# One transfer of 16 KB rows for each chunk of gate and up weights, in place of two of 8 KB rows

## Chip, cores and metric

The kernel runs on the 8 cores of one Trainium2 chip. Every core works on its own 2048 of the 16384 rows and has its own copy of the weights; the cores exchange nothing. The metric is the device time of the slowest core, in microseconds (us).

## What is computed

Input `x` is 4 x 4096 x 2048 in float32. Both sublayers sit between layer norms:

```python
x = x + _layernorm(attn(_layernorm(x)))
x = x + _layernorm(ffn(_layernorm(x)))

# attn: einsum('bes,st->bet', x, Wr + Wc) + bias, with decayed upper triangles:
#   Wr[i, j] = w0[i] * dv0 ** (j - i),  Wc[i, j] = w1[j] * dv1 ** (j - i)  for j >= i
# ffn:
h = silu(einsum('bsh,hi->bsi', x, w_gate)) * einsum('bsh,hi->bsi', x, w_up)
h_sparse = _sparsify_2to4(h)      # of each 4 neighbours the 2 largest by magnitude stay
out = einsum('bsi,ih->bsh', h_sparse, w_down)   # H = 2048, I = 8192
```

## The kernel before

**Attention.** A product with the decayed triangles is two running sums, so it is done on VectorE with scans (lines 711 and 717) over 16 tiles of 128 rows. ScalarE does the norms and writes the normed tile `vst`, TensorE (PE) transposes it (line 610) and ScalarE copies it into `vT` (line 966). The first four tiles come before any product; the other twelve are spread between the slots of the next part. GpSimd (the POOL queue) loads the constants `w0b`, `w1b` and `bb` and then begins on the weights; SP's queue loads `x` into `xt` and stores `y` (`xt` to `yd`).

**Gate and up.** Rows are taken in four groups of 512 (g), the 8192 inner columns in 16 spans (sp) of 512. A unit is one pair (g, sp); `BLOCKS` gives the order of the 64 units: group 0 with spans 0 to 4, groups 0 and 1 with 5 to 9, groups 1 to 3 with 0 to 4, groups 2 and 3 with 5 to 9, all four with 10 to 15. A unit has four slots (r = 0 to 3), and each slot uses one chunk: 128 columns of gate and 128 of up, for all 2048 inputs, which is 128 rows of 4096 float32 elements in `gu`, 2 MB, and is converted to bf16 on its way into `wpk`, 1 MB. A slot is 32 matmuls of 128x512 (lines 632 and 635). A loaded chunk serves as many units as its block has groups: 1, 2, 3, 2 and 4 in the five blocks. There are 104 loads in all (`NL`).

**Loading of chunks.** GpSimd walks through the loads in order. `load_w(n)` (line 553) takes buffer `BUF[n]`, of nine at first and of six later, waits until PE has finished the last slot that used its old chunk (`s_gu` at `LAST[PREV[n]] + 1`), and issues two transfers of half a row each, which both raise `d_wg[BUF[n]]` by 16. PE waits at the start of a slot for `landed(n)` (line 622), which is 32 for each load that this buffer has had. Loads 2 to 8 wait for steps of attention as well (line 566). While the 104 loads go out, GpSimd does nothing else; after them it loads `yb` and stores `out`.

**Behind a slot.** ScalarE makes silu of the gate half into `sg` (line 997), VectorE multiplies it with the up half into `h` (line 786) and, once per unit, applies the 2:4 mask (lines 790 to 810). PE waits before a slot for `s_silu` and `s_h` of three slots earlier. SP's queue stores each unit's `h` to `hsd` (`store_h`, line 416).

**Down.** The last product is a 2 x 2 block scheme with seven products (M1 to M7) in place of eight, twice, for two pairs of row groups. Its inputs are prepared during the gate and up part:
- weights: `load_wf` (SP, line 422) brings 2 MB of `wd` in rows of 16 KB into `wf`, VectorE makes the sums (`sum_w`, line 747), ScalarE casts two parts, and ScalarE's own queue stores seven parts to `wdc` (line 981) in rows of 2 KB. `load_wf(k)` waits first for the store of k - 2 (line 427, `d_ws`). This happens 32 times from unit 16 on.
- hidden values: for each of 16 items (`A_ITEMS`, mostly three units apart) `load_aw` (SP, line 431) waits for the stores of the item before and loads two times 1 MB of `hsd` in rows of 4 KB; VectorE makes five sums (`sum_a`, lines 764 to 771), in its order ahead of the product of the same slot; `store_aw` (SP, line 443) stores 2.5 MB to `hcd` in rows of 4 KB.

All of SP's transfers are issued in one order written out by hand (lines 494 to 533): a wait of `load_wf` or `load_aw` holds back the stores and loads behind it. The products (line 662) then take `pb` from `wdc` and `pa` from `hcd` or `hsd`, each with five buffers, and VectorE and ScalarE combine, norm and add.

The transfers of SP's queue are queue 1 in the profile, those of ScalarE queue 10, those of GpSimd queue 0; all run on the core's 16 DMA engines.

Of the kernel before, what the change touches and what calls it, by code (L numbers as in the profile page):

```python
# [22 lines left out]
KT = D // 128  # L23
# [26 lines left out]
BUF = [n if n < NWP + NE else (n - NWP - NE) % NWP for n in range(NL)]  # L50
# [2 lines left out]

def landed(n):

    return 32 * sum(BUF[m] == BUF[n] for m in range(n + 1))

# [92 lines left out]
def x_buf(i):  # L152

    return i if i < 4 else (i - 4) % 3
# [54 lines left out]
def hs_stored(q, sems, u):  # L209

    for b in range(3):
        q.wait_ge(sems[b], 16 * ((u - b) // 3 + 1))


def build_core():
    nc = bass.Bass("TRN2", target_bir_lowering=False)
    x_d = nc.dram_tensor("x", [R, D], F32, kind="ExternalInput").ap()
    gu_d = nc.dram_tensor("gu", [NCH, 128, KT * 256], F32, kind="ExternalInput").ap()
# [14 lines left out]
    with st:  # L233
# [33 lines left out]
        def AA(name, cols, dt, off):  # L267
            return nc.alloc_sbuf_tensor_at(name, [128, cols], dt, offset=off).ap()
# [13 lines left out]
        wpk = [AA(f"wpk{i}", KT * 256, BF16,  # L282
                  R3 + 8192 * i if i < NWP else R2_ + 32768 + 8192 * (i - NWP))
               for i in range(NWP + NE)]
# [39 lines left out]
        def sem(name):  # L324
            return st.enter_context(nc.semaphore(name))
# [8 lines left out]
        d_wg = [sem(f"d_wg{i}") for i in range(NWP + NE)]  # L334
# [59 lines left out]
        def _(y):  # L394
# [36 lines left out]
            def load_aw(n):  # L431

                _, P, m = A_ITEMS[n]
                if n:
                    y.wait_ge(d_as, 48 * n)
                hs_stored(y, d_hs, a_ready(n))
                for a in range(2):
                    y.dma_start(out=aw[:, 8 * G * a:8 * G * (a + 1)]
                                .rearrange("p (s c) -> p s c", s=2),
                                in_=hs_d[2 * P + a, 2 * m:2 * m + 2, :, :]  # L440
                                .rearrange("s p c -> p s c")).then_inc(d_aw, 16)

            def store_aw(n):
                _, P, m = A_ITEMS[n]
                y.wait_ge(s_aw, 4 * n + 4)
                y.dma_start(out=hc_d[P, 0:3, m, :, :].rearrange("j p c -> p j c"),
                            in_=aw[:, 0:12 * G].rearrange("p (j c) -> p j c", j=3)
                            ).then_inc(d_as, 16)
                y.dma_start(out=hc_d[P, 3, m, :, :],
                            in_=aw[:, 16 * G:20 * G]).then_inc(d_as, 16)  # L450
                y.dma_start(out=hc_d[P, 4, m, :, :], in_=ax[:, :]).then_inc(d_as, 16)
# [91 lines left out]
        @block.gpsimd  # L543
        def _(p):
            p.dma_start(out=w0b[:, :], in_=w0b_d[:, :]).then_inc(d_c0, 16)
            p.wait_ge(d_x[0], 16)
            p.dma_start(out=w1b[:, :], in_=w1b_d[:, :]).then_inc(d_cg, 16)
            p.dma_start(out=bb[:, :], in_=bb_d[:, :]).then_inc(d_cg, 16)
            for i in range(1, 4):
                p.wait_ge(d_x[i], 16)  # L550
            HB = KT * 128

            def load_w(n):

                c = LOADS[n]
                if PREV[n] >= 0:
                    p.wait_ge(s_gu, LAST[PREV[n]] + 1)
                for q in range(2):
                    p.dma_start(out=wpk[BUF[n]][:, q * HB:(q + 1) * HB],  # L559
                                in_=gu_d[c, :, q * HB:(q + 1) * HB]  # L560
                                ).then_inc(d_wg[BUF[n]], 16)

            for m in range(NL):
                if 2 <= m < NWP + NE:

                    p.wait_ge(s_att, 3 * (m - 1))
                load_w(m)

            def load_y(i):
                if i == 0:  # L570
                    p.wait_ge(s_gu, NSLOT)
                    hs_stored(p, d_hs, NU - 1)
                    for b in range(4):
                        p.wait_ge(d_y[b], 16 * sum(x_buf(j) == b for j in range(NT)))
                b = i % 2 if i < NT - 2 else i - NT + 4
                if b >= 2:
                    p.wait_ge(s_z, 8 * (NP * PRODS - 1))
                elif i >= 2:
                    p.wait_ge(s_o, 3 * (i - 1))
                p.dma_start(out=yb[b][:, :],  # L580
                            in_=y_d[i * 128:i * 128 + 128, :]).then_inc(d_yb[b], 16)

            load_y(0)
            load_y(1)
            for i in range(NT):
                t = i % 4
                p.wait_ge(s_oa, 2 * (i + 1))
                if i < NT - 1:
                    for c in range(2):
                        p.dma_start(out=out_d[i * 128:i * 128 + 128, c * HD:(c + 1) * HD],  # L590
                                    in_=C[i // 8][i // 4 % 2, c][t][:, :]
                                    ).then_inc(d_o[t], 16)
                if i + 2 < NT - 2:
                    load_y(i + 2)
                if i == NT - 5:
                    load_y(NT - 2)
                    load_y(NT - 1)

        @block.tensor
        def _(t):  # L600
# [13 lines left out]
            for u in range(NU):  # L614
                g, sp = UNITS[u]
                for r in range(4):
                    q = 4 * u + r
                    for i, _ in TEN[q]:
                        transposes(i)
                    n = load_of(u, r)  # L620
                    wp = wpk[BUF[n]]
                    t.wait_ge(d_wg[BUF[n]], landed(n))
                    if r == 0:
                        t.wait_ge(s_vcp, 8 * g + 7)
                    if q >= 3:
                        t.wait_ge(s_silu, q - 2)
                        t.wait_ge(s_h, q - 2)
                    for k in range(KT):
                        if r == 0 and k == 8:
                            t.wait_ge(s_vcp, 8 * (g + 1))  # L630
                        mv = vT[:, (g * KT + k) * G:(g * KT + k) * G + G]
                        t.matmul(gp[q % 3], wp[:, 256 * k:256 * k + 128], mv,  # L632
                                 start=(k == 0), stop=(k == KT - 1),
                                 skip_group_check=True)
                        mm = t.matmul(pp[q % 3], wp[:, 256 * k + 128:256 * k + 256], mv,  # L635
                                      start=(k == 0), stop=(k == KT - 1),
                                      skip_group_check=True)
                    mm.then_inc(s_gu, 1)
# [433 lines left out]
```

## Time and profile before

| | us |
|---|---|
| median of 3 runs | 2811.02 |
| lowest and highest of the 3 | 2725.66, 3231.7 |
| the profiled execution | 2719.84 |
| its span on the slowest core (core 6) | 2718.3 |
| spans of the eight cores | 2707.4 to 2718.3 |

The profile shows one execution on the slowest core. PE is TensorE, PEld its weight loads, DVE VectorE, ACT ScalarE, POOL GpSimd, SP SyncE; SPq is SP's queue. "us to landing" is from the issue of a transfer to its arrival. The share of a DMA queue is the time of its packets as a part of the time of 16 engines, so the packets' mean time is the share times 16 times the stretch over their number. Shares of several queues can add up to a little over 100%.

### The profile page before, as it was taken

Reading aid. Unit: us, or ns where it says so; the run is one execution under the profiler, and the core shown is the slowest. Engines: PE = TensorE matmul, PEld = TensorE weight load, DVE = VectorE, ACT = ScalarE, POOL = GpSimd, SP = SyncE. Lnnn points to the kernel's source line nnn. Section 1 sums busy time; section 2 is a strip of 40 time slices with the busy share of each in tenths; the row PEclk is TensorE's granted clock in tenths of the full one; section 3 lists DMA queues with packets and bytes.
Section 4 is the critical chain, followed back from the end, with each engine's and each line's share of the span. In section 5 each row is a group of like instructions: output and inputs, shape, how many; then the busy total and the mean of one; then the engine's idle time right before and its main releaser. Section 6 shows DMA issues by size and latency. Waiting matters only on the chain.

```text
span 2718.3 us, 30881 instructions; the slowest of 8 cores (2707.4 to 2718.3 us)
## 1 busy us (share of the span) xinstructions
PE 2556.0 (94%) x11793; PEld 1169.8 (43%) x12032; DVE 1289.3 (47%) x1394; ACT 633.8 (23%) x860; POOL 136.2 (5%) x261
## 2 busy tenths in 40 slices
PE   0499999999999999899999999999989999999998
PEld 0244444444444444344444444444434444444443
DVE  7999889354555444545465454554200124200135
ACT  5787776211111111111111111111000001200003
POOL 1011000000000000000000000000000000000001
PEclk9999999999999999999999999999999999999999
DMA  9899767669999999999997887966798668985566
GB/s 196 166 187 201 180 140 135 149 150 231 219 233 222 223 214 227 220 228 214 237 227 163 221 203 209 230 174 183 239 303 292 229 226 283 330 296 230 232 232 217
DMA packets 128496, 590.84 MB, mean 217 GB/s; under 512 B 10208, under 2 KB 10208, under 8 KB 110944
## 3 DMA queue, kind: packets, MB, share of 16 engines
q1 hardware_dynamic: 62160, 386.98, 43.0%
q0 software_dynamic: 37008, 143.15, 32.2%
q10 hardware_dynamic: 29184, 58.72, 9.4%
q8 instruction: 98, 1.61, 0.3%
q14 instruction: 46, 0.38, 0.1%
HBM read 531.67 MB, written 167.77 MB: 257 GB/s over the span
## 4 chain that ended last, share of the span: by engine, by line
PE 78%; DMA 15%; DVE 4%; issue 2%; ACT 1%; SPq 0%; POOL 0%; DVEq 0%; ACTq 0%; POOLq 0%
PE ps L635 28%; PE ps L632 26%; PE ps L662 24%; DMA aw<-hsd 7%; DMA hcd<-ax 5%; DMA yb<-yd 1%; DMA pa<-hcd 1%; DMA bb_s<-bb 1%; DMA out<-ch 1%; DVE S L717 0%; PE ps L610 0%; DMA xt<-x 0%; DVE S L724 0%; DVE S L728 0%; DVE xt L741 0%
## 5 line engine op out<-in xcount | busy, mean ns | idle before, releaser
L635 PE MATMUL ps<-vT,wpk 128*128 128x512 bf16 x4096 | 1555.8, 380 | 9.7 <-ACT vT L966 0.8
L632 PE MATMUL ps<-vT,wpk 128*128 128x512 bf16 x3929 | 1493.3, 380 | 16.8 <-DVE h L786 16.8
L662 PE MATMUL ps<-pb,pa 128*128 128x512 bf16 x3512 | 773.3, 380 | 18.6 <-DMA pa<-hcd 11.7
L632 PEld LDWEIGHTS ps<-vT,wpk 128*128 128x128 bf16 x4096 | 400.8, 98 | 503.3 <-issue 22.6
L635 PEld LDWEIGHTS ps<-vT,wpk 128*128 128x128 bf16 x4096 | 401.1, 98 | 483.2 <-issue 3.4
L662 PEld LDWEIGHTS ps<-pb,pa 128*128 128x128 bf16 x3584 | 351.0, 98 | 440.7 <-issue 19.7
L786 DVE TENSOR_TENSOR h<-sg,ps 128x512 bf16<-128x512 f32 x256 | 175.1, 685 | 650.5 <-ACT sg L997 646.3
L997 ACT ACTIVATE sg<-ps 128x512 f32<-128x512 f32 x256 | 152.4, 596 | 1237.1 <-PE ps L635 1200.4
L818 DVE TENSOR_TENSOR ch<-ch,ps 128x512 f32<-128x512 f32 x64 | 43.8, 684 | 398.3 <-ACT ch L1026 225.6
L559 POOL DMA_DIRECT2D wpk<-gu x208 | 110.0, 534 | 1668.8 <-PE ps L635 1595.2
L1026 ACT COPY ch<-ps 128x512 f32<-128x512 f32 x64 | 36.8, 588 | 366.5 <-PE ps L662 366.5
L610 PE MATMUL ps<-eye_s,vst 128*128 128x128 bf16 x256 | 20.1, 242 | 105.7 <-ACT vst L952 105.7
L810 DVE TENSOR_TENSOR h<-h,habs 128x2048 bf16<-128x2048 bf16 x64 | 78.4, 1225 | 7.0 <-DVE habs L807 0.5
L807 DVE TENSOR_TENSOR habs<-habs,t 128x2048 bf16<-128x2048 bf16 x64 | 78.4, 1225 | 6.7
L846 DVE SCALAR_TENSOR_TENSOR ch<-ch,rz,yb 128x1024 f32<-128x1024 f32 x32 | 39.6, 1280 | 71.7 <-DMA yb<-yd 71.7
L711 DVE TENSOR_TENSOR_SCAN S<-dvc,S 128x2048 f32<-128x2048 f32 x16 | 70.8, 4424 | 1.3
L717 DVE TENSOR_TENSOR_SCAN S<-dvc,u 128x2048 f32<-128x2048 f32 x16 | 70.7, 4418 | 0.2
L764 DVE TENSOR_TENSOR aw<-aw 128x2048 bf16<-128x2048 bf16 x16 | 19.5, 1221 | 100.1 <-DMA aw<-hsd 100.1
L610 PEld LDWEIGHTS ps<-eye_s,vst 128*128 128x128 bf16 x256 | 18.2, 109 | 109.2 <-issue 106.4
L820 DVE TENSOR_TENSOR ch<-ch,ps 128x512 f32<-128x512 f32 x32 | 21.9, 684 | 88.5 <-ACT ch L1026 88.5
L1013 ACT ACTIVATE ch<-ch,nbz 128x1024 f32<-128x1024 f32 x32 | 36.7, 1148 | 98.9 <-DVE ch L846 98.1
L590 POOL DMA_DIRECT2D out<-ch x30 | 15.8, 532 | 757.2 <-ACT ch L1013 755.4
(68 smaller groups left out, 1163.9 us busy)
## 6 DMA issues: line engine op xcount, KB each, us to landing
pb<-wdc SPq DMA_DIRECT2D x56, 2048.0 KB, 10.6
wpk<-gu POOLq DMA_DIRECT2D x208, 512.0 KB, 18.3
wf<-wd SPq DMA_DIRECT2D x32, 2048.0 KB, 19.8
wdc<-wo ACTq DMA_DIRECT2D x32, 1792.0 KB, 35.5
pa<-hcd SPq DMA_DIRECT2D x40, 1024.0 KB, 12.6
hsd<-h SPq DMA_DIRECT2D x64, 512.0 KB, 13.5
aw<-hsd SPq DMA_DIRECT2D x32, 1024.0 KB, 21.0
hcd<-aw SPq DMA_DIRECT2D x16, 1536.0 KB, 25.0
```

What stands on the lines that cost most here:

```text
L559: p.dma_start(out=wpk[BUF[n]][:, q * HB:(q + 1) * HB], in_=gu_d[c, :, q * HB:(q + 1) * HB]).then_inc(d_wg[BUF[n]], 16)
L632: t.matmul(gp[q % 3], wp[:, 256 * k:256 * k + 128], mv, start=(k == 0), stop=(k == KT - 1), skip_group_check=True)
L635: mm = t.matmul(pp[q % 3], wp[:, 256 * k + 128:256 * k + 256], mv, start=(k == 0), stop=(k == KT - 1), skip_group_check=True)
L662: mm = t.matmul(bank[i], pa[n % NPB][:, c * G + rt * 128:c * G + rt * 128 + 128], pb[n % NPB][:, c * HD + q * 512:c * HD + q * 512 + 512], ...
L711: v.tensor_tensor_scan(S0[:, :], dvc[:, 0:1].broadcast_to([128, D]), S0[:, :], 0.0, ALU.mult, ALU.add).then_inc(s_att, 1)
L717: v.tensor_tensor_scan(S1[:, :], dvc[:, 1:2].broadcast_to([128, D]), u_[:, :], 0.0, ALU.mult, ALU.add).then_inc(s_att, 1)
L786: v.tensor_tensor(hb[:, r * G:(r + 1) * G], sg[q % 2][:, :], pp[q % 3], ALU.mult).then_inc(s_h, 1)
L807: v.tensor_tensor(h3, h3, t1[:, :].unsqueeze(1).broadcast_to([128, 4, G]), ALU.is_ge).then_inc(s_msk, 1)
L810: v.tensor_tensor(hb[:, :], hb[:, :], habs[:, :], ALU.mult).then_inc(s_hs, 1)
L818: v.tensor_tensor(c, c, bank[i], ALU.add).then_inc(s_za, 1)
L846: v.scalar_tensor_tensor(zc, zc, rz[:, i:i + 1], yb[yi][:, c * HD:(c + 1) * HD], ALU.mult, ALU.add).then_inc(s_o, 1)
L997: s.activation(sg[q % 2][:, :], gp[q % 3], AF.Silu).then_inc(s_silu, 1)
```

## The change

Each chunk is loaded by one transfer of whole rows, 4096 float32 elements read and 4096 bf16 elements written. The semaphore of a buffer then rises by 16 for a load and not by 32, and `landed` follows. The order of the loads, their waits and their buffers stay as they are.

```diff
@@ -53,7 +53,7 @@
 def landed(n):
-    return 32 * sum(BUF[m] == BUF[n] for m in range(n + 1))
+    return 16 * sum(BUF[m] == BUF[n] for m in range(n + 1))
@@ -548,17 +548,13 @@
             for i in range(1, 4):
                 p.wait_ge(d_x[i], 16)
-            HB = KT * 128
-
             def load_w(n):
                 c = LOADS[n]
                 if PREV[n] >= 0:
                     p.wait_ge(s_gu, LAST[PREV[n]] + 1)
-                for q in range(2):
-                    p.dma_start(out=wpk[BUF[n]][:, q * HB:(q + 1) * HB],
-                                in_=gu_d[c, :, q * HB:(q + 1) * HB]
-                                ).then_inc(d_wg[BUF[n]], 16)
+                p.dma_start(out=wpk[BUF[n]][:, :],
+                            in_=gu_d[c, :, :]).then_inc(d_wg[BUF[n]], 16)
```

## Rows read from the trace of the kernel before

**Rows 1.** The page, head and first part: span, busy time and instructions of each engine
```profile
span 2718.3 us, 30881 instructions; the slowest of 8 cores (2707.4 to 2718.3 us)
...
PE 2556.0 (94%) x11793; PEld 1169.8 (43%) x12032; DVE 1289.3 (47%) x1394; ACT 633.8 (23%) x860; POOL 136.2 (5%) x261
```

**Rows 2.** Instructions on tile wpk: ns min/median/max, first and last start; who waited; landings
```profile
L635 PE MATMUL ps<-vT,wpk x4096: 377/379/632, 113.9 to 1914.6; 128*128 128x512 bf16 x196
...
L559 POOL DMA_DIRECT2D wpk<-gu x208: 527/534/762, 26.4 to 1791.8; - x104
...
  POOL wpk L559: 1595.2, 95
...
DMA to landing us min/median/max: 5.1/18.3/50.8
```

**Rows 3.** Waits of PE over the whole span: us in total, times, longest
```profile
PE ps L610 <- ACT vst L952: 105.7, 4, 50.9
PE ps L632 <- DVE h L786: 16.8, 3, 10.3
PE ps L662 <- DMA pa<-hcd: 11.7, 1, 11.7
```

**Rows 4.** By stretches: length; PE, PEld, DVE, ACT, POOL busy; PEclk, DMA share, GB/s
```profile
955.00:1240.00 285.00, 271.93 (x1229) 122.95 (x1253) 140.71 (x169) 37.47 (x53) 20.55 (x39) 0.98 1.03 223
```

**Rows 5.** The chain that ended last, 990 to 1305 us: start, us, what
```profile
990.25 40.60 DMA aw<-hsd
...
1038.41 42.34 DMA hcd<-ax
1081.41 48.14 DMA aw<-hsd
...
1173.52 42.92 DMA aw<-hsd
...
1267.44 37.27 DMA aw<-hsd
```

**Rows 6.** Waits of VectorE (DVE), 955 to 1320 us
```profile
DVE aw L764 <- DMA aw<-hsd: 54.6, 4, 22.4
```

**Rows 7.** Waits of SP's queue, 955 to 1320 us
```profile
SPq L427 <- DMA wdc<-wo: 229.0, 8, 40.4
```

**Rows 8.** The page, DMA queues over the whole span: packets, MB, share of 16 engines
```profile
q0 software_dynamic: 37008, 143.15, 32.2%
```

**Rows 9.** DMA queues, 28 to 46 us, loads of gu alone
```profile
q0 software_dynamic: 785, 2.89, 101.1%
```

**Rows 10.** DMA queues, 1240 to 1262 us, all three at work
```profile
q0 software_dynamic: 461, 1.68, 68.6%
q1 hardware_dynamic: 464, 1.74, 20.8%
q10 hardware_dynamic: 458, 0.91, 10.8%
```

**Rows 11.** DMA queues, 1084 to 1092 us, queue 1 with rows of 16 KB
```profile
q1 hardware_dynamic: 85, 1.36, 58.5%
q0 software_dynamic: 87, 0.32, 33.1%
q10 hardware_dynamic: 87, 0.18, 5.7%
```

**Rows 12.** DMA queues, 1000 to 1290 us
```profile
q0 software_dynamic: 5670, 20.65, 51.0%
q1 hardware_dynamic: 6127, 33.01, 38.8%
q10 hardware_dynamic: 5231, 10.55, 11.7%
```

**Rows 13.** Instructions on tile xt, 50 to 113 us: who they waited for (us, times); landings
```profile
  ACT ra L934: 1.2, 1
...
DMA to landing us min/median/max: 7.3/11.4/12.9
```

## What the change should do: the prediction

> **What bounds the kernel now.** I read the first part of the page, then PE's work by stretches, then the waits of PE, and only then the DMA views. The span is 2718.3 us and PE is busy in 94% of it [rows 1]; the execution took 2719.84 us, so 1.5 us lie outside the span. The matmuls over gate and up weights, 4096 on each of two lines, run from 113.9 to 1914.6 us [rows 2]: 1800.7 us, or 0.220 us for each one started, against 0.38 us from start to end of one, so they overlap and PE is issuing almost without a break. One chunk of weights (a slot) is 32 of them, 7.0 us, and a unit of four slots is 28.1 us.
>
> The reader is then to ask who makes PE wait. Over the whole run there are three entries of note: 105.7 us for the first four row tiles of attention (ScalarE's vst), 16.8 us in three waits for VectorE's product h, and 11.7 us for the first pa of the down products [rows 3]. None names wpk, the tile that the change loads. The instructions that load wpk wait for PE, 1595.2 us in 95 waits, and not the other way round [rows 2]. So the loads are ahead of their use, and the direct worth of a quicker one is nothing.
>
> The indirect worth sits where the DMA engines are full. In the 285 us from 955 to 1240 they show a share of 1.03, and PE is busy 271.9 us [rows 4]; this stretch, with the item that ends behind it at about 1311, is where I place the 16.8 us. The chain of waits shows why: the A sums take the load of aw, five VectorE operations and the stores of hcd in turn, each load waiting for the stores before it, and each load or store takes 37 to 48 us in the rows shown [rows 5]. An item is due every third unit, 84 us, and the loads start 91, 92 and 94 us apart (1081.41-990.25, 1173.52-1081.41, 1267.44-1173.52). VectorE waits 54.6 us for aw there [rows 6], and behind that wait in its order stands the product h, for which PE waits. SP's queue is held besides for 229.0 us by the stores of wdc ahead of load_wf [rows 7], and store_h, load_aw and store_aw stand behind that wait. This loop of SP and ACT transfers is the only place I see where the change can reach PE.
>
> **The change part by part.**
>
> *Issues.* GpSimd issues 208 halves at 0.534 us [rows 2]; 104 go. One with rows twice as long is not in the trace: it costs at least 0.534 us, if by rows, at most 1.07 us, if by bytes. Either way GpSimd has 7.0 us for it in each slot and waits on PE most of that time, so the step is nothing on the path; I take 0. Its queue has nothing else until the end but yb and out.
>
> *The wait of PE.* It waited for 32 counts of two halves and waits for 16 of one; the last byte decides both, so 0. If the loads' cover were gone, PE would wait up to a landing for a chunk, 18.3 us at the median and 50.8 at most [rows 2]. From the tables of the kernel, a buffer is given back at least five whole slots, 35 us, ahead of the slot that needs its next chunk, and up to seventeen; the long landings must have fallen on the long intervals, since PE never waited. The sharing below gives gu a larger part, so its landings get shorter if anything.
>
> *Packets.* Queue 0 has 37,008 packets [rows 8]. Counted from the code: 208 x 128 rows of gu, 16 x 128 of yb, 30 x 128 of out, 3 x 128 of constants, and 16 for each of the 257 transfers' counts, which is 37,008 exactly. So a row is one packet. After the change 13,312 gu packets and 1,664 counts are gone: 22,032. Where gu runs alone, 785 packets of 8 KB read take 101.1% of 16 engines over 18 us [rows 9]: 0.371 us each, 322 GB/s read. In the mix of all three queues (1240 to 1262 us) a gu packet takes 0.686 x 16 x 22 / 461 = 0.524 us, SP's 4 KB packet 0.158 and ACT's 2 KB packet 0.083 [rows 10]. The packet after the change (16 KB read, 8 KB written) is in no row. From above: twice 0.524, 1.048 us. From below: SP's packet of 16 KB in a like mix, 0.585 x 16 x 8 / 85 = 0.881 us [rows 11]. I take 1.048, since it is the same queue with the same conversion, and since in that same window gu's packets still took 0.487 us for half the bytes: size does not seem to make bytes cheaper. At 1.048 the DMA time of gu is unchanged; at 0.881 it falls 16%.
>
> *Sharing.* The counts of packets in a mix are nearly equal whatever their size: 461, 464, 458 [rows 10] and 87, 85, 87 with SP's packets at 16 KB [rows 11]. So each engine gives each waiting queue one packet in turn, and a queue's share of time goes by its packet size. That is the step which speaks against the change. The Trainium skill ("DMA: Bandwidth & Descriptors", section "Queues, rings and completion order") has the same rule, a turn for each queue at packet granularity, with 9 to 17 descriptors as typical for a packet. The trace agrees on the turns; its unit here is one row.
>
> A turn of all three takes 0.524 + 0.158 + 0.083 = 0.765 us now and 1.289 us after. So while gu has work waiting, SP and ACT get 41% fewer packets. But gu's demand is set by PE: in block 3 a chunk serves two units, so a unit needs two chunks, 32 packets of 8 KB per engine in 28.1 us. Now that is 32 x 0.765 = 24.5 us with gu present and 3.6 us without. After it is 16 x 1.289 = 20.6 us with and 7.5 us without. A turn of SP and ACT alone takes 0.241 us, so they get 32 + 3.6/0.241 = 47 packets each per unit now and 16 + 7.5/0.241 = 47 after. What they lose in a burst they get back before the next. The engines are at 101.5% over the 290 us from 1000 to 1290 [rows 12], so this is a division of a full resource, and total bytes don't change. An item's cycle spans three units, so it meets both kinds of time. I take 0 for it, plus 2 us for those transfers that end inside a burst.
>
> *Start.* The first loads of gu go out beside attention. x for tiles 4 and on shares with them: 8 packets per engine, so a turn longer by 0.37 us is up to 3 us more on landings of 7.3 to 12.9 us. No operation on xt waited for a DMA from 50 to 113 us [rows 13]. Between 0 and 3 us; I take 0.
>
> *Sum.* 2719.84 + 0 + 0 + 2 + 0 = 2722 us.
>
> **The rivals.**
>
> *Slower: SP's loss in bursts is not given back.* The mechanism is the turn above, and its place the A items from 990 to 1311 us. An item has 32 packets of load and 40 of store per engine; if all fell in time with gu present, each would wait 0.524 us longer, 38 us an item, 151 us over four, and, since VectorE is already late, nearly all would pass to PE: 2871 us. It makes the kernel slower by over 2% from 54 us, about a third of the full price. For it: the equal counts, and that SP and ACT wait on each other, so that a late transfer also starts the next late. Against it: gu cannot be present for more than its bytes allow.
>
> *Faster: fewer, longer packets use the engines better.* With 0.881 us a chunk of 16 packets saves 2.7 us, 5.3 us per unit, some 16 us in an item's cycle of 92. The items would keep up with 84 us and the 16.8 us on PE would go: 2703 us. With the 11.7 us at pa too, which has no gu beside it and so should stay, 2691 us. This is the floor: even all of it is 1%.
>
> *The row is cut in two again when descriptors are made.* Then queue 0 keeps its 26,624 gu packets, only the counts go, and the time is 2720 us. For it: queue 0 shows no converting packet above 8 KB read. Against it: SP's wf rows of 16 KB go as one packet each, 1.36 MB in 85 [rows 11].
>
> *Other bound.* That GpSimd or wpk becomes the bound has nothing for it in these rows.
>
> **How the numbers follow.** Forecast (hidden, 2703 to 2760, where the upper end is a quarter of the slower rival's price) 0.73; row cut in two 0.10; faster 0.09; slower rival, 2775 and up, 0.08. About 2% is what can be told from no change here. Over 2% faster needs 54 us, more than all waits of PE behind the start, so 0.02 for what I don't see; slower 0.07; same 0.91. The runs shown have a median of 2811.02 us, 3.4% above the profiled execution, with a lowest of 2725.66. My sum is made against 2719.84; the range runs from 2700, inside the faster rival, to 2830, since a median over few runs may again lie at 2811 for a kernel that is unchanged, and it takes in the first third of the slower rival.
>
> **What would show it.** Right: queue 0 with 22,032 packets and the same bytes and nearly its 32.2% share; the mix with equal counts and a gu packet near 1.05 us; PE's waits for h between 0 and 50 us; no wait of PE for wpk; matmuls of the gate and up part again about 1801 us from first to last. The forecast is wrong if aw's landings grow by over 10 us at the median from 955 to 1320 us, or if PE's waits for h pass 54 us.

## The result, and the profile after

| | before | after |
|---|---|---|
| median of 6 runs each | 2725.86 us | 2738.39 us |
| lowest to highest | 2722.36 to 3231.7 us | 2736.53 to 2906.66 us |
| ratio, 95% interval | | 1.0051 [1.0035, 1.0067] |
| profiled execution | 2719.84 us | 2736.53 us |
| mean span of the 8 cores in it | 2712.2 us | 2724.6 us |

The change makes the kernel half a per cent slower, some 14 us. That is within 2%, but well outside no change, and it is not the 2 us that I forecast. (The highest times are executions in which one die's cores ran at a lower clock; the ratio leaves them out.)

After, core 7 is the slowest, with 2734.7 us; before, the same core had 2712.6 us (core 6 was the slowest). The comparisons below are therefore core 7 against core 7, or means over the eight cores. First the page of after, its head, queues and loads, to be read beside [rows 1, 2, 8]:

```profile
span 2734.7 us, 31016 instructions; the slowest of 8 cores (2709.7 to 2734.7 us)
...
PE 2575.6 (94%) x12032; PEld 1173.0 (43%) x12032; DVE 1289.0 (47%) x1394; ACT 633.9 (23%) x860; POOL 81.1 (3%) x157
...
q1 hardware_dynamic: 62160, 386.98, 41.7%
q0 software_dynamic: 22032, 143.14, 29.4%
...
L556 POOL DMA_DIRECT2D wpk<-gu x104 | 54.9, 528 | 1740.0 <-PE ps L631 1662.0
```

The change does what it says: 104 issues, and exactly the 22,032 packets counted from the code, with the same bytes. An issue with rows of 16 KB takes 0.528 us, no more than one with 8 KB: it costs by rows. Even the engines' time for queue 0 falls, from 32.2% to 29.4%. So the load itself got cheaper, and the kernel slower.

The waits of PE on core 7 after, the view to be read beside [rows 3]; on core 7 before, the same entries were 105.9, 16.1 and 10.8 us:

```profile
PE ps L606 <- ACT vst L948: 115.0, 5, 51.4
PE ps L628 <- DVE h L782: 19.4, 3, 8.1
PE ps L658 <- DMA pa<-hcd: 9.5, 1, 9.5
PE ps L658 <- ACT ch L1022: 3.6, 1, 3.6
```

PE still waits nowhere for wpk. The entry that grew most is vst, of attention: 9.1 us more, in five waits where there were four. That is where gu's first loads run beside the round trips of x and y (a round trip is a store of y and then the load of x into the same buffer).

Where core 7's 22.1 us lie is read from the gate/up matmuls alone by stretches (us, PE busy and matmuls, PEclk, DMA share, GB/s). Before:

```profile
100.00:121.00 21.00, 7.28 (x31) 1.00 0.58 146
230.00:280.00 50.00, 48.54 (x225) 1.00 1.02 206
280.00:955.00 675.00, 669.89 (x3100) 1.00 0.86 188
955.00:1340.00 385.00, 368.94 (x1691) 0.98 1.02 225
```

After:

```profile
100.00:121.00 21.00, 2.96 (x8) 1.00 0.52 143
230.00:280.00 50.00, 43.57 (x190) 0.91 1.01 204
280.00:955.00 675.00, 669.16 (x3095) 1.00 0.81 187
955.00:1340.00 385.00, 365.59 (x1667) 0.98 1.02 226
```

A gate/up matmul is worth 1799.7 us / 8192 = 0.220 us. By 121 us 23 are missing, 5.1 us: the start moves from 113.7 to 118.0 us, 4.3, and the chain of waits has the first six matmuls 0.43 us or more apart, where before it was the first two. Then 35 are missing behind the late vst, 7.7 us, 5 more by 955 us, 1.1, and 24 at the A items, 5.3. Behind the last gate/up matmul come another 3.0 us. The sum is the whole 22.1 us to a tenth or so. 12.8 of it are of the attention stage and not of the items; 2.3 of these lie at a lower clock that nothing ties to the change, as is shown next.

The missing 35, in the view of all instructions by stretches (columns as in [rows 4]), after:

```profile
230.00:280.00 50.00, 45.23 (x206) 20.61 (x204) 40.45 (x29) 37.29 (x50) 2.64 (x5) 0.91 1.01 204
250.00:254.00 4.00, 2.59 (x19) 2.07 (x20) 3.58 (x6) 3.62 (x5) 0.00 (x0) 0.58 1.01 160
268.00:280.00 12.00, 12.00 (x48) 4.92 (x47) 8.62 (x6) 11.25 (x18) 0.53 (x1) 0.81 1.02 212
```

PE stands idle for 4.8 us, in one wait for vst; before, it was busy in all 50. The granted clock, 1.00 before, is 0.58 from 250 to 254 us, near the lower of its two levels (1.2 of 2.4 GHz), and the chain of waits has two matmuls 0.43 us apart there and not 0.22; the 16 transposes ahead of them take 1.86 us, before 1.06. With these 0.4 and 0.8 us the stop costs 6.0 us. Most of the rest of the 7.7 lies in the line from 268 to 280 us: PE is busy throughout, but at a clock of 0.81, which is worth 12 x 0.19 = 2.3 us. Nothing shows that this comes of the stop: in the same twelve microseconds cores 6 and 7 have 0.81 and the six others 1.00, core 2 among them, which had stopped for 5.7 us. (PE also has 16 short transposes fewer in these 50 us, which it does later.)

**Where the first 4.3 us come from.** Two issues on SP's queue, after (core 7):

```profile
45.54 0.33 SPq L405 DMA_DIRECT2D yd<-xt  x1
60.71 0.33 SPq L400 DMA_DIRECT2D xt<-x  x1
76.39 1.91 ACT L890 ACTIVATE junk<-xt 128x2048 bf16<-128x2048 f32 x1 [6.31 <-DMA xt<-x]
```

and before:

```profile
45.18 0.33 SPq L405 DMA_DIRECT2D yd<-xt  x1
56.40 0.33 SPq L400 DMA_DIRECT2D xt<-x  x1
```

The load of x (L400 in both) writes the buffer out of which y was just stored, so it waits for that store's landing. The store goes out at the same time in both, but the load 4.3 us later. The landings, from the view of transfers issued between 45 and 62 us (last column, us), after:

```profile
yd<-xt SPq DMA_DIRECT2D x1, 1024.0 KB, 15.1
xt<-x SPq DMA_DIRECT2D x1, 1024.0 KB, 15.5
```

against 11.1 and 13.0 us before. The round trip grows by 6.5 us, and ScalarE, which before did not wait for x at all, waits 6.31 us. Before, it came to the same operation at this moment:

```profile
69.63 1.89 ACT L894 ACTIVATE junk<-xt 128x2048 bf16<-128x2048 f32 x1
```

The load of x had landed at 56.40 + 13.0 = 69.4 us. So there was no wait, and hardly any slack: 0.2 us. After the change, the next round trip is in the chain of work that ended last (start, length, what):

```profile
66.55 18.77 DMA yd<-xt
85.40 10.28 DMA xt<-x
95.81 2.01 ACT junk L890 x2
...
113.44 2.10 ACT vst L948
...
118.04 0.59 PE ps L628
...
253.27 0.43 PE ps L628
```

Before, the chain of this stretch ran through VectorE's scans and not through a DMA. So the round trip of x and y was just short of being the bound of the start, and longer turns of gu have made it the bound.

**Queues.** After, core 7, when all three had work (1140 to 1150 us), and 1000 to 1290 us, to be read beside [rows 10 to 12]:

```profile
q0 software_dynamic: 96, 0.74, 52.4%
q1 hardware_dynamic: 99, 1.05, 41.8%
q10 hardware_dynamic: 96, 0.20, 5.1%
...
q0 software_dynamic: 2866, 20.92, 47.0%
q1 hardware_dynamic: 5732, 31.09, 39.7%
q10 hardware_dynamic: 5467, 11.00, 14.4%
```

Equal counts again, so the turn by packets holds with a packet of 16 KB read. The counts are near each other in single microseconds too (q0, q1, q10: 7, 11, 7 from 1140 us and 12, 9, 12 from 1147 us), where a turn of nine such rows would hold an engine for over 7 us; so a turn here is one row. That packet takes 0.524 x 16 x 10 / 96 = 0.873 us, not 1.048; on core 7 before, in the same ten microseconds, 231 packets with 67.1% took 0.465 us each, twice that 0.930. (About one packet in nine of queue 0 is a count and not a row, 16 for each 128 rows, before and after; so a row itself takes about an eighth longer than these means, and the comparison holds.) Over 1000 to 1290 us a packet of queue 0 goes from 0.422 us (5625, 51.2%) to 0.470 x 16 x 290 / 2866 = 0.761 us, 10% less than twice as much. But the others' packets get longer there: queue 1 from 0.300 us (6051, 39.1%) to 0.321, queue 10 from 0.100 (5185, 11.2%) to 0.122. The megabytes of the three don't rise, 64.1 before and 63.0 after. With gu alone, from 28 to 46 us, the packet takes 0.894 x 16 x 18 / 341 = 0.755 us against 0.938 x 16 x 18 / 675 = 0.400 us for the half. The Trainium skill ("DMA: Bandwidth & Descriptors", "Queues, rings and completion order") states this turn of queues by packets; the trace agrees in its counts of 96, 99 and 96, with one row as the packet.

**A table for what follows.** Means over the eight cores of each kernel's profiled execution, us: "start" is the first gate/up matmul, "gate/up" from the first to the last of them; then PE's waits for vst behind 121 us, for h, and for wpk; then the median landings of the stores of y and of the loads of x issued from 40 to 80 us; that of aw from 955 to 1320 us; and that of wdc there.

```
                      start gate/up  vst    h    wpk  yd<-xt xt<-x  aw   wdc
before                113.6 1798.5  0.0  14.3    0.0  11.1  12.7  35.2  54.4
after                 116.9 1810.2  5.4  18.9    0.0  15.0  15.3  35.5  41.6
e1 halves, first 9    114.3 1818.7  7.4  23.7    0.1  11.4  12.8  38.6  44.9
e2 halves, first 40   114.4 1812.7  0.0  27.5    0.0  11.3  13.1  35.9  43.2
e3 halves, from 40    118.5 1812.7  6.3  19.2    0.3  16.0  15.7  35.7  53.5
e4 two of 64 rows     119.0 1812.2  5.1  19.8    0.0  15.3  15.3  38.0  47.1
e5 rearranged         119.2 1820.3  7.7  24.7    0.0  16.9  15.9  39.0  48.2
e6 quarters           114.3 1834.1  0.0   0.5   41.9  10.7  12.6  23.4  35.2
e7 eighths            114.1 1912.0  0.0   1.2  105.2  10.8  12.2  18.7  30.0
e8 change again       119.8 1816.3  6.6  22.4    0.0  17.0  16.8  38.4  46.5
e9 loose quarters     113.9 1822.0  0.1   0.9   28.2  11.4  12.6  33.8  46.9
e10 q. and whole      113.8 1831.4  0.1  14.7   21.7  11.3  12.6  37.2  55.7
e11 loose eighths     113.7 1832.0  0.1   0.9   35.2  11.3  12.8  24.9  34.1
e12 items spread      114.4 1798.4  0.3  13.6    0.5  11.6  13.0  33.5  53.5
```

In the mean over the cores the span grows by 12.4 us (2712.2 to 2724.6), and the start by 3.3, the vst waits by 5.4 and the h waits by 4.6.

Every ratio below is to the kernel before, run on the same chip beside it. e1 to e4 share a chip, e5 to e8 a second, e9 to e11 a third, and e12 has a fourth. The medians of before there were 2738.00 to 2743.27 us, against 2725.86 above, and no profile of before was taken there. So times are not compared from one group to another, and the waits of a row are safest compared within its group: a few us of h waits between a row and the row of before can be of the chip. The starts and landings do not have this doubt, as every kernel whose first loads are halves has 113.6 to 114.4 us and landings of about 11 and 13 us, on all chips.

### The profile page after: what moved, and what is told of

It reads as the page before. It is cut to its first block, busy times and chain, and to the rows that moved or that the text cites. A ratio compares the mean times of both kernels' runs of the same rounds, so it can differ in the third digit from the quotient of the medians.

```text
span 2734.7 us, 31016 instructions; the slowest of 8 cores (2709.7 to 2734.7 us)
## 1 busy us (share of the span) xinstructions
PE 2575.6 (94%) x12032; PEld 1173.0 (43%) x12032; DVE 1289.0 (47%) x1394; ACT 633.9 (23%) x860; POOL 81.1 (3%) x157
## 3 DMA queue, kind: packets, MB, share of 16 engines
q0 software_dynamic: 22032, 143.14, 29.4%
## 4 chain that ended last, share of the span: by engine, by line
PE 82%; DMA 10%; DVE 3%; another core or an unknown queue 1%; issue 1%; ACT 1%; SPq 0%; POOL 0%; DVEq 0%; ACTq 0%; POOLq 0%
PE ps L628 30%; PE ps L631 30%; PE ps L658 22%; DMA yb<-yd 3%; DMA aw<-hsd 2%; DMA hcd<-ax 2%; DMA xt<-x 1%; DMA yd<-xt 1%; DMA pa<-hcd 1%; DMA out<-ch 1%; DMA bb_s<-bb 1%; PE ps L606 0%; ACT ch L1009 0%; DVE ch L842 0%
## 5 line engine op out<-in xcount | busy, mean ns | idle before, releaser
L628 PE MATMUL ps<-vT,wpk 128*128 128x512 bf16 x4096 | 1558.7, 381 | 19.8 <-DVE h L782 19.4
L631 PE MATMUL ps<-vT,wpk 128*128 128x512 bf16 x4096 | 1558.4, 380 | 0.0
L556 POOL DMA_DIRECT2D wpk<-gu x104 | 54.9, 528 | 1740.0 <-PE ps L631 1662.0
L792 DVE TENSOR_TENSOR mx<-habs 128x1024 bf16<-128x1024 bf16 x64 | 44.3, 693 | 7.0 <-DVE habs L786 0.5
## 6 DMA issues: line engine op xcount, KB each, us to landing
pa<-hcd SPq DMA_DIRECT2D x40, 1024.0 KB, 11.2
```

The lines of the kernel that those rows point to most:

```text
L556: p.dma_start(out=wpk[BUF[n]][:, :], in_=gu_d[c, :, :]).then_inc(d_wg[BUF[n]], 16)
L628: t.matmul(gp[q % 3], wp[:, 256 * k:256 * k + 128], mv, start=(k == 0), stop=(k == KT - 1), skip_group_check=True)
L792: v.tensor_tensor(mxv, hv[:, :, 0, :], hv[:, :, 1, :], ALU.max)
```

## The experiments

The theory: a gu packet of twice the length takes longer in each turn, and what SP's and ACT's transfers lose shows wherever a round trip had little slack, at the start and at the A items. The rivals: the number or issue of the transfers matters and not the packets' length; the start alone is the loss; or the items alone. Most edits are one function in this frame, laid over the kernel after (n is the number of the load, 104 in all):

```diff
+def PIECES(m):
+
+    return ...
 def landed(n):
 
-    return 16 * sum(BUF[m] == BUF[n] for m in range(n + 1))
+    return sum(16 * PIECES(m) for m in range(n + 1) if BUF[m] == BUF[n])
...
-                p.dma_start(out=wpk[BUF[n]][:, :],
-                            in_=gu_d[c, :, :]).then_inc(d_wg[BUF[n]], 16)
+                P = PIECES(n)
+                HB = KT * 256 // P
+                for q in range(P):
+                    p.dma_start(out=wpk[BUF[n]][:, q * HB:(q + 1) * HB],
+                                in_=gu_d[c, :, q * HB:(q + 1) * HB]
+                                ).then_inc(d_wg[BUF[n]], 16)
```

With `return 2` it is the kernel before. Each experiment below shows what stands there.

### e1: halves for the first nine loads

```diff
+    return 2 if m < 9 else 1
```

> The changed kernel, but loads 0 to 8, which go out before PE's first gate matmul, in two halves of 8 KB rows again. Theory A (turns): in the start a queue-0 packet of 16 KB makes the stores of y and the loads of x, which take turns with it, land 4 us later each, and the first gate matmul moves from 113.7 to about 118 us. Then this kernel has the first gate matmul back at 113 to 115 us, and takes 4 to 6 us less than the changed kernel, ratio to before about 1.003. Theory B (only the A items between 955 and 1320 us lose): no gain, ratio 1.005. Theory C (what counts is the number of transfers, not their rows): the start comes back too, as under A; run e4 tells A and C apart.

Measured: 1.0051 [1.0029, 1.0074]. The start came back, 114.3 us against 116.9 for the whole change, and both landings with it (11.4 and 12.8 us). But the time did not: the waits for vst, a stage later, were 7.4 us and those for h 23.7. The packets' length sets the landings of x and y, that is shown; that the start alone is the loss is not so, and the 4 to 6 us that I expected to gain did not come.

### e2: halves for the first forty loads, and e3: halves from the fortieth on

```diff
+    return 2 if m < 40 else 1
```

> The changed kernel with loads 0 to 39 in two halves, whole rows from load 40 on, that is from about 400 us on, behind the whole attention part. Theory A: the first gate matmul is at 113 to 115 us, PE's waits for vst behind 121 us (4.8 us on core 7 of the changed kernel) are gone, and ratio to before is 1.000 to 1.003, the rest being the A items. Theory B: ratio 1.005, with the loss wholly in PE's waits for h.

```diff
+    return 1 if m < 40 else 2
```

> The complement: whole rows for loads 0 to 39, halves from load 40 on. Theory A: first gate matmul at 115 to 119 us, waits for vst as in the changed kernel, waits for h from 955 to 1320 us as before (11 to 17 us); ratio 1.003 to 1.004. Theory B: ratio 1.000. If e2 and e3 add up to the 0.5% of the change, the two places are separate.

Measured: e2 1.0031 [1.0016, 1.0047], e3 1.0057 [1.0039, 1.0076]. They divide the run in two. In e2 start and vst are as before (114.4 and 0.0 us) and the h waits are 27.5 us, the highest of all: with long packets the items' part costs by itself some 0.3%. In e3 start and vst are as after (118.5 and 6.3 us), and this part alone costs as much as the whole change (e4, on the same chip, has 1.0051); I had expected 1.003 to 1.004. The two don't simply add up (0.31% and 0.57% against 0.51% and, in e8, 0.70%). The h waits do not divide as the ratios do: on this one chip they were 19.2 us in e3, whose items ran with halves, and 19.8 in e4, whose items ran with whole rows. How high they are there in the kernel before is not known, so that whole rows lengthen them is shown by e2 alone, on cores whose waits spread from 16.9 to 36.0 us. One wait of e2, seen from PE (core 7, 1150 to 1240 us) and from VectorE:

```profile
PE ps L637 <- DVE h L791: 25.9, 1, 25.9
...
DVE aw L769 <- DMA aw<-hsd: 36.1, 1, 36.1
```

VectorE waits 36.1 us for a single load of aw, and PE, whose product h stands behind it, 25.9. The same on core 0 after the change:

```profile
1158.51 1.23 DVE L760 TENSOR_TENSOR aw<-aw 128x2048 bf16<-128x2048 bf16 x1 [33.63 <-DMA aw<-hsd]
...
PE ps L628 <- DVE h L782: 24.2, 1, 24.2
```

PE bears some 10 us of such a wait (36.1 less 25.9, 33.6 less 24.2) and 12 us of a shorter one (on core 7, 23.2 less 11.1 before and 20.2 less 8.1 after), and then stops. Before, VectorE's waits for aw were of 22 to 23 us at most [rows 6]; after, the longest was above 27 us on five of the eight cores. So the mean of the landings says little (35.2 us before, 35.5 after, 35.9 in e2); what reaches PE is what each single wait has above some 12 us. Core 7 shows it without a long one: of its waits for aw after, 19.7, 15.8 and 20.2 us, PE gets 7.6, 3.7 and 8.1, the whole 19.4; before it was 11.1 of 23.2, 3.7 of 15.8 and 1.3.

### e4: two transfers, of 64 rows of 16 KB each

```diff
+    return 2
...
+                for q in range(2):
+                    p.dma_start(out=wpk[BUF[n]][64 * q:64 * q + 64, :],
+                                in_=gu_d[c, 64 * q:64 * q + 64, :]
+                                ).then_inc(d_wg[BUF[n]], 16)
```

> Each chunk by two transfers of 64 rows of 16 KB each: as many transfers as before, packets as long as after. Theory A (turns by packet length): as the changed kernel, first gate matmul at 115 to 119 us, ratio 1.004 to 1.006, queue 0 with 13312 gu packets. Theory C (number of transfers): as before, first gate matmul at 113 to 114 us, ratio 1.000.

Measured: 1.0051 [1.0032, 1.0069], with landings of 15.3 and 15.3 us and 5.1 us of vst waits, all as after. Two issues, two transfers and two counts, as before the change, and still its whole loss: the number of transfers is out, the length of the row is in.

### e5: one transfer, its rows named as two pieces of 8 KB

```diff
-                p.dma_start(out=wpk[BUF[n]][:, :],
-                            in_=gu_d[c, :, :]).then_inc(d_wg[BUF[n]], 16)
+                p.dma_start(out=wpk[BUF[n]].rearrange("p (q c) -> p q c", q=2),
+                            in_=gu_d[c, :, :].rearrange("p (q c) -> p q c", q=2)
+                            ).then_inc(d_wg[BUF[n]], 16)
```

> Each chunk by one transfer, as in the changed kernel, but each row named as two pieces of 8 KB read and 4 KB written, so that one transfer has 256 packets of the length of before. Theory A (a turn goes by packet length): as before, first gate matmul at 113 to 116 us, no waits of PE for vst behind 121 us, store of y near 45 us landing in about 11 us, ratio 0.999 to 1.002. Theory C (one transfer per chunk is what costs): ratio 1.004 to 1.006 and the first gate matmul at 116 to 120 us. If queue 0 shows 13312 gu packets the pieces were merged and the run tells nothing.

Measured: 1.0062 [1.004, 1.0083]. It could not answer its question, since the pieces of a row, which lie side by side, went as one packet all the same. The page:

```profile
q0 software_dynamic: 22032, 143.14, 30.5%
```

So it is the change once more, and it costs the same.

### e6: quarters, and e7: eighths

```diff
+    return 4
```

> Each chunk by four transfers of 4 KB read and 2 KB written per row. Theory A: the other two queues get more turns than before; the store of y near 45 us lands in 8 to 9 us and the load of x behind it in 9 to 11, the loads of aw land sooner than the 33 to 37 us of before in the crowded stretch, PE's waits for h fall under the 11 to 17 us of before, ratio 0.994 to 0.999. Against it: if shorter packets use the engines worse (a fixed time in each), the DMA engines, at 1.0 in that stretch, do less, and the ratio is 1.00 to 1.01 with waits for h above 17 us.

```diff
+    return 8
```

> Each chunk by eight transfers of 2 KB read and 1 KB written per row. The dose goes on: theory A gives again a little less than e6 or the same, as long as gu's own packets get enough turns: gu needs 128 packets per engine and 28 us in block 3, at turns of about 0.13 + 0.16 + 0.08 = 0.37 us that is 47 us, more than there is, so here the chunks themselves come late, PE waits for wpk for the first time, and the time is well above before (ratio over 1.02). GpSimd issues eight for a chunk, about 4.2 us of 7.0.

Measured: e6 1.0158 [1.0132, 1.0185], e7 1.0369 [1.0342, 1.0397]. The other direction of the same lever. Aw's landings fall to 23.4 and 18.7 us, and the h and vst waits are all but gone, as the turns predict. But now gu is the one that loses: PE waits for wpk, which it does in neither kernel, by 41.9 and 105.2 us in the mean. For e7 this was expected; for e6 I had expected 0.994 to 0.999 and priced only what SP and ACT gain. The largest entry of core 7 in e7:

```profile
PE ps L637 <- DMA wpk<-gu: 107.0, 16, 19.6
```

Packets of 4 and 2 KB read make GpSimd's loads late, those of 16 KB make SP's and ACT's late. Queue 0's share of the engines is 33.0 and 33.8% here, against 32.2% before, so its packets take some 4 and 10% more time in all, over the longer spans; what gu lacks is in the main turns. In e7 the issue has a part that no run separates: GpSimd takes about 0.57 us for each of eight issues, 4.5 us of a slot's 7.0. Of the lengths tried, halves are the best.

### e8: the change again, beside e5 to e7

> The changed kernel as it is, on the chip and against the same runs of before as e5 to e7. All theories: ratio 1.004 to 1.006, first gate matmul at 115 to 120 us on the eight cores, PE's waits for vst behind 121 us of 4 to 8 us.

Measured: 1.007 [1.0036, 1.0104], in agreement with 1.0051 [1.0035, 1.0067], though above the 1.006 that I expected at most. The first gate matmul was at 119.8 us, and the vst waits were 6.6 us.

### e9, e10, e11: the length chosen by the slack of each load

If the balance is between two waits, loads with much slack could take shorter packets, and only the others keep halves. A load is loose here when its buffer comes free nine slots or more ahead of the first use:

```diff
+FIRST_USE = [min(4 * u + r for u in range(NU) for r in range(4) if load_of(u, r) == n)
+             for n in range(NL)]
+LOOSE = [PREV[n] >= 0 and FIRST_USE[n] - LAST[PREV[n]] - 1 >= 9 for n in range(NL)]
...
+    return 4 if m >= 40 and LOOSE[m] else 2
```

> From load 40 on, the loads whose buffer comes free at least nine slots (63 us) ahead of their first use go in quarters (4 KB read a row), the others, with five slots (35 us), in halves; loads 0 to 39 in halves. Theory A (turns by packet length, with the DMA engines full from about 955 to 1320 us): the quarters lend turns to SP and ACT where gu can wait, PE's waits for h fall from 11 to 17 us to 0 to 8, and PE waits for wpk not at all or under 5 us. Time 5 to 15 us under before, ratio 0.994 to 0.999. Against it: if what is short is bytes and not turns, the time given to SP comes off the next tight load, PE waits for wpk by what it no longer waits for h, ratio 0.999 to 1.005.

For e10 and e11 in turn:

```diff
+    return 2 if m < 40 else 4 if LOOSE[m] else 1
```

> As e9, but the loads with five slots go whole, in 16 KB rows, as in the changed kernel. Theory A: tight loads get more turns by bytes and loose ones fewer; PE's waits for wpk are nil, its waits for h between those of e9 and before, 3 to 15 us; ratio 0.995 to 1.001. If packet length had no effect on who waits, e9, e10 and before would be the same.

```diff
+    return 8 if m >= 40 and LOOSE[m] else 2
```

> As e9, but the loose loads in eighths (2 KB read a row). Theory A with bytes short: the loose loads now take more than their 63 us in the crowded stretch and hold up the tight ones behind them in the same queue; PE waits for wpk 10 to 40 us there, ratio 1.002 to 1.015, and no waits for h. If it is still as good as e9, the queue had room.

Measured: e9 1.0078 [1.0058, 1.0097], e10 1.0074 [1.0055, 1.0094], e11 1.0107 [1.009, 1.0124]. Slower, all three; e9 and e10 lie outside what I expected, and e10 has 21.7 us of wpk waits where I expected none. In e9 the h waits are gone (0.9 us) and wpk waits of 28.2 us stand in their place; core 7:

```profile
PE ps L642 <- DMA wpk<-gu: 37.9, 7, 10.1
```

As I read it, a load that has slack when the tables are drawn up spends it in the queue, where the tight load behind it waits too; e11, with still shorter packets for the loose loads, fits this (35.2 us). In these three runs, choosing whose packets are long moved the wait from h to wpk and did not remove it.

### e12: the A items spread, on the kernel before

What is left is to ask less of the engines where they are full. This one is laid over the kernel before, with halves, and moves only the units at which five items are due:

```diff
-A_ITEMS = [(17, 0, 3), (20, 0, 4), (23, 0, 0), (26, 1, 0), (29, 0, 1), (32, 1, 1),
-           (35, 0, 2), (38, 1, 2), (41, 1, 3), (44, 1, 4), (48, 0, 5), (51, 1, 5),
+A_ITEMS = [(17, 0, 3), (20, 0, 4), (23, 0, 0), (26, 1, 0), (29, 0, 1), (33, 1, 1),
+           (37, 0, 2), (41, 1, 2), (43, 1, 3), (45, 1, 4), (48, 0, 5), (51, 1, 5),
```

> The kernel before, with chunks in halves, but in the table of the A items the units 32, 35, 38, 44 become 33, 37, 41 and 43, 45 for the items behind (29, 33, 37, 41, 43, 45 in place of 29, 32, 35, 38, 41, 44), so that an item is due every fourth unit, 112 us, where chunks come densest, and every second where they come half as often. Theory A (the loop of aw loads and hcd stores needs 91 to 94 us a turn there, since the DMA engines are full, and 84 is what it has): the loop keeps up, VectorE's wait for aw falls under 30 us from 955 to 1320 us, PE's waits for h fall from 11 to 17 us to 0 to 6, PE doesn't wait for wpk; ratio to before 0.993 to 0.998. If bytes alone decide, PE's waits for h turn into waits for wpk as in e9, ratio 0.999 to 1.006.

Measured: 0.9971 [0.9947, 0.9994]. It is the only version faster than both kernels, by 0.3%, and the interval ends near 1. It missed the 0 to 6 us of h waits, though: they are 13.6 us. VectorE's waits behind 955 us on core 7 say why:

```profile
DVE aw L764 <- DMA aw<-hsd: 28.9, 4, 10.7
DVE h L786 <- DMA hsd<-h: 21.6, 1, 21.6
```

The waits for aw fell, as meant (52.1 us on core 7 before), but one of 21.6 us for a store of h came in; all eight cores have it, with 16.4 to 21.7 us, and before none had. What that store stood behind, on SP's queue of core 7 (a wait from 1168 to 1208 us, two issues, the landing of the second as the last number, and VectorE's next product):

```profile
SPq L427 <- DMA wdc<-wo: 39.7, 1, 39.7
...
1207.86 0.33 SPq L428 DMA_DIRECT2D wf<-wd  x1
...
1210.66 0.38 SPq L419 DMA_DIRECT2D hsd<-h  x1
...
hsd<-h SPq DMA_DIRECT2D x1, 512.0 KB, 55.4
...
1266.16 1.28 DVE L786 TENSOR_TENSOR h<-sg,ps 128x512 bf16<-128x512 f32 x2 [21.62 <-DMA hsd<-h]
```

VectorE had finished this h at 1189.8 us. Its store was issued 21 us later, behind load_wf, which had waited for wdc [rows 7], and behind the 2 MB of wf and the 2.5 MB of store_aw; it took 55.4 us to land, until 1266.1 us, and VectorE went on at 1266.16. What an earlier issue of it would bring, no run tried. Where the 0.3% come from is open as well: the profiled execution has the same mean span as the profile of before from the other chip (2712.5 and 2712.2 us), so the two rows of the table can't show it.

## Why the prediction was wrong, step by step

**Start: failed.** I counted a load of x with "8 packets per engine, a turn longer by 0.37 us is up to 3 us more", and took 0 because no operation on xt waited. Two things were missed. The load waits for the store of y out of the same buffer, so two landings grow in a row, 11.1 to 15.0 and 12.7 to 15.3 us in the mean: 6 to 7 us, not 3. And no wait of ScalarE for x is not the same as slack: on core 7 the slack was 0.2 us. The start moved by 3.3 us in the mean, 4.3 on core 7, the late tiles reached PE again as 5.4 us of vst waits, and the 4.8 us of these on core 7 cost 6.0, with the clock granted behind them. e3, which has this part alone, costs 1.0057.

**Sharing: right in the mean, mis-sized in its 2 us.** The turn was as described, counts of 96, 99, 96, and the mean is given back as worked out: aw's median landing moved by 0.3 us, where I named 10 us as the mark of failure. But the term for "those transfers that end inside a burst" was 2 us and measured more: h waits of 18.9 against 14.3 us, 4.6 us in the mean over the cores, 5.3 us of missing matmuls on core 7, and in e2, which has this part alone, 0.31%, some 8 us. The step reasoned from means, while PE loses only what a single wait has above some 12 us. Why long waits bunch so that wdc's landings even fall (54.4 to 41.6 us) and aw's longest grows is not settled; no run took the order of SP's queue apart.

**Packets: the wrong bound taken.** 1.048 us was taken for the new packet, and 0.873 measured; the lower bound of 0.881 was nearly exact. That is in part luck: the bound was from SP's packets, of which fewer are counts (1.36 MB is 83 rows of 85 packets). Part of it is the window, as 0.930 for two halves shows; over a longer stretch the saving is 10%, between the two bounds of 0 and 16%. "Size does not seem to make bytes cheaper" compared two queues, and within one it does a little. Queue 0's share of the engines was to stay near 32.2% and is 29.4%. It gained nothing, which is how the faster rival fell: the others' packets grew by about what gu's saved, and the engines' share is 1.02 before and after.

**The slower rival** had the right sign and the right turn behind it, but not the right place or price: it put 151 us at the A items if nothing were given back, where the mean is given back, and the larger part of the loss is of the attention stage (in the mean 3.3 and 5.4 us, against 4.6 of h waits). It had a chance only for over 54 us. Between 2 and 54 us I had a range and no term.

**What held.** Issues 0 (GpSimd's 0.528 us for an issue, all of it beside its waits for PE) and the wait of PE 0 (no wpk wait). 22,032 packets, and the row was not cut in two. The h waits were within 0 to 50 us. The gate and up part was to be 1801 us again and was 1814 on core 7, so that sign failed. Measured against my 2722 us, the profiled execution took 2736.53 us.

## What to carry to other kernels

Where queues take turns by packets, the length of a row is a weight: doubling it for one queue lengthened the landings beside it (11.1 to 15.0 us for y), even though its bytes stayed and its time on the engines fell. Where that queue's demand is fixed, the mean can come back (aw, 35.2 and 35.5 us) and single waits still grow. Price it on each round trip (a store, and then the load into its buffer, count both) that has little slack, and not only on the mean; read the slack itself, as the landing against the first use, and not the absence of waits; and where the engines are full, changing packet lengths moves the wait from one consumer to another, as e6, e7 and e9 to e11 did, while moving transfers in time is what may relieve it, as e12 did by 0.3%.

The Trainium skill ("DMA: Bandwidth & Descriptors", "Rules for kernel authors") advises transfers of 1 MiB or more over 128 partitions for the highest bandwidth. The runs agree as far as the load's own cost goes, 0.755 us for a packet of 16 KB read alone against twice 0.400; the kernel's time, at 1.0051, went the other way.

## What was not expected of the hardware

- A packet of queue 0 with conversion and 16 KB read takes 0.755 us alone where two of 8 KB take 0.800, and 0.873 us in the mix where two took 0.930. While it gets cheaper, the packets beside it get longer (0.300 to 0.321 us, 0.100 to 0.122 us); no run took that apart.
- GpSimd's issue costs the same for rows of 8 and 16 KB, 0.53 us, with 128 rows each.
- Two pieces of a row that lie side by side, named as separate in the access pattern, went as one packet (e5: 22,032).
- The four microseconds around the end of PE's stop of 4.8 us had a granted clock of 0.58, and the stop cost 6.0 us with it.
- From 268 to 280 us, after the change and with PE busy, cores 6 and 7 were granted 0.81 and the six others 1.00; no run tells why.
